# Edge loop: a third message buffer, one turn for both tiles' attributes, one vector part moved from ScalarE to VectorE

## The edit

The one-hots and the messages get three buffers in place of two. The edge attributes of both tiles, which lie 39 columns apart in the records, are turned by one transpose of 71 columns, and the first weight matrix is spread to fit, with zero rows for the columns between. Of the six scaled vector parts of a step ScalarE makes two (before: three) and VectorE four (before: three); the second matmul of the first tile is narrower by 128 columns.

```diff
+ATTRS = (TPS - 1) * REC + HID
...
-        c.w_f1 = sbuf(c, "w_f1", [TPS * HID, TPS * HID], F32, stack)
+        c.w_f1 = sbuf(c, "w_f1", [ATTRS, TPS * HID], F32, stack)
...
-    BY_ACT = ((0, 1), (0,))
+    BY_ACT = ((0,), (0,))
...
-    SLOTS = 8
+    SLOTS, RING = 8, 3
...
-        hot = sb("hot", [P, 2, TPS, P])
+        hot = sb("hot", [P, RING, TPS, P])
...
-               sb("messages", [P, TPS, SLOTS, MUL])[:])
+               sb("messages_1", [P, TPS, SLOTS, MUL])[:], sb("messages_2", [P, TPS, SLOTS, MUL])[:])
...
                 pool.wait_ge(weights_ready, u + 1)
-                freed(pool, sums_ready, u, 2)
+                freed(pool, sums_ready, u, RING)
                 nc.gpsimd.tensor_tensor(
-                    msg[b][:, :, 1:4, :], far[:, r, :, 4 * MUL:].rearrange("p k (m v) -> p k m v", m=3),
+                    msg[u % RING][:, :, 1:4, :], far[:, r, :, 4 * MUL:].rearrange("p k (m v) -> p k m v", m=3),
...
-                for k in range(TPS):
-                    last = nc.tensor.matmul(attr_ps[k * HID:k * HID + HID, :], c.recs[:, u * TPS + k, 0:HID],
-                                            c.ident[:], start=True, stop=True)
-                last.then_inc(turned, 1)
+                both = c.recs[:, u * TPS:u * TPS + TPS, :].rearrange("p k r -> p (k r)")
+                nc.tensor.transpose(attr_ps, both[:, 0:ATTRS], c.ident[:]).then_inc(turned, 1)
...
             def one_hot(u):
 
-                freed(dve, sums_ready, u, 2)
+                freed(dve, sums_ready, u, RING)
...
             def messages(u):
                 r = u % UNROLL
-                of = msg[u % 2]
+                of = msg[u % RING]
                 scaled = lambda m: far[:, r, :, m * MUL:(m + 1) * MUL]
                 dve.wait_ge(weights_ready, u + 1)
-                freed(dve, sums_ready, u, 2)
+                freed(dve, sums_ready, u, RING)
```

More of the change, by code:

```diff
@@ L1223, in _ @@
             for k in range(TPS):
-                sp.dma_start(c.w_f1[k * HID:k * HID + HID, k * HID:k * HID + HID], ins("W_f1")).then_inc(late_in, 16)
+                sp.dma_start(c.w_f1[k * REC:k * REC + HID, k * HID:k * HID + HID], ins("W_f1")).then_inc(late_in, 16)
             rows = c.far.rearrange("(b p) r -> p b r", p=P)
@@ L1455, in interaction_edges @@
         inner_t = c.pair[:, (NB + 8) * FB:(NB + 8) * FB + TPS, 0, :]
-        attr_t = c.pair[0:TPS * HID, (NB + 8) * FB + TPS, 0, :]
+        attr_t = c.pair[0:ATTRS, (NB + 8) * FB + TPS, 0, :]
         soft = sb("soft", [P, P])
@@ L1465, in interaction_edges @@
         sum_ps = psum(c, "sum_ps", [P, D], stack)
-        inner_ps, attr_ps, hid_ps = tail_ps[:, 0:SUP], tail_ps[0:TPS * HID, SUP:SUP + P], tail_ps[:, SUP + P:D]
+        inner_ps, attr_ps, hid_ps = tail_ps[:, 0:SUP], tail_ps[0:ATTRS, SUP:SUP + P], tail_ps[:, SUP + P:D]
         @block.sync
@@ L1572, in add_first @@
                 freed(pe, sums_added, u, 1)
-                of, n = msg[u % 2], 1 + len(BY_ACT[0])
-                nc.tensor.matmul(sum_ps[:], hot[:, u % 2, 0, :], of[:, 0, 0:FB, :], start=True, stop=False)
-                nc.tensor.matmul(sum_ps[:, 0:n * MUL], hot[:, u % 2, 0, :], of[:, 0, ADDED:ADDED + n, :], start=False,
+                of, n = msg[u % RING], 1 + len(BY_ACT[0])
+                nc.tensor.matmul(sum_ps[:], hot[:, u % RING, 0, :], of[:, 0, 0:FB, :], start=True, stop=False)
+                nc.tensor.matmul(sum_ps[:, 0:n * MUL], hot[:, u % RING, 0, :], of[:, 0, ADDED:ADDED + n, :], start=False,
                                  stop=False)
             def add_second(u):
-                of, n = msg[u % 2], 1 + len(BY_ACT[1])
-                nc.tensor.matmul(sum_ps[:, 0:n * MUL], hot[:, u % 2, 1, :], of[:, 1, ADDED:ADDED + n, :], start=False,
+                of, n = msg[u % RING], 1 + len(BY_ACT[1])
+                nc.tensor.matmul(sum_ps[:, 0:n * MUL], hot[:, u % RING, 1, :], of[:, 1, ADDED:ADDED + n, :], start=False,
                                  stop=False)
-                nc.tensor.matmul(sum_ps[:], hot[:, u % 2, 1, :], of[:, 1, 0:FB, :], start=False, stop=True) \
+                nc.tensor.matmul(sum_ps[:], hot[:, u % RING, 1, :], of[:, 1, 0:FB, :], start=False, stop=True) \
                     .then_inc(sums_ready, 1)
@@ L1641, in scale_firsts @@
                         at = R_SH + 1 + m
-                        last = nc.scalar.activation(msg[u % 2][:, k, ADDED + 1 + m, :], msg[u % 2][:, k, RAW, :],
+                        last = nc.scalar.activation(msg[u % RING][:, k, ADDED + 1 + m, :], msg[u % RING][:, k, RAW, :],
                                                     ACT.Copy, scale=c.recs[:, u * TPS + k, at:at + 1])
@@ L1661, in one_hot @@
             def one_hot(u):
-                freed(dve, sums_ready, u, 2)
+                freed(dve, sums_ready, u, RING)
                 for k in range(TPS):
                     t = u * TPS + k
-                    last = nc.vector.tensor_scalar(hot[:, u % 2, k, :], c.iota_tile[:, 0:P], c.i_local[:, t:t + 1], None,
+                    last = nc.vector.tensor_scalar(hot[:, u % RING, k, :], c.iota_tile[:, 0:P], c.i_local[:, t:t + 1], None,
                                                    ALU.is_equal)
```

## The program it belongs to

```python
s0 = jnp.concatenate([pd0, pd0, ip1], axis=-1)
...
w = ssp(edge_attr @ W_f1) @ W_f2 * (ssp(s0 @ W_s1) @ W_s2)
w1, w2, w3, w4 = jnp.split(w, 4, axis=-1)
x0e, x1e = split_irreps(x[edge_src])
sh0, sh1 = (edge_sh[:, 0], edge_sh[:, 1:4])
out0 = w1 * x0e * sh0[:, None] + w4 * (jnp.einsum('eum,em->eu', x1e, sh1) / jnp.sqrt(3.0))
out1 = w2[:, :, None] * x0e[:, :, None] * sh1[:, None, :] + w3[:, :, None] * x1e * sh0[:, None, None]
edge_feat = merge_irreps(out0, out1)
out = jax.ops.segment_sum(edge_feat, edge_dst, num_segments=old_x.shape[0])
```

## Baseline

| what | value |
|---|---|
| median of 3 runs | 1506.24 us (1505.31 to 1507.08) |
| profiled execution, own time | 1509.6 us |
| its span | 1507.8 us |
| PE, DVE busy in 1000 to 1100 us | 99.99 us, 99.49 us |
| ACT, POOL busy in 1000 to 1100 us | 80.23 us, 85.99 us |
| granted TensorE clock in 1000 to 1100 us | 1.00 |

### Its profile

How to read it: one execution, slowest core, us unless ns; L and a number is a source line. 1 busy time by engine, 2 the same in 40 slices (tenths; PEclk the granted TensorE clock), 3 DMA queues, 4 the chain that set the end, 5 groups by cost and what they waited for, 6 DMA issues and landing times. The chain is left out here.

```text
span 1507.8 us, 22349 instructions
## 1 busy us (share of the span) xinstructions
PE 1367.3 (91%) x6738; PEld 804.4 (53%) x6738; DVE 1111.6 (74%) x1995; ACT 781.6 (52%) x2004; POOL 708.4 (47%) x752
## 2 busy tenths in 40 slices
PE   5779899899999789999967799999999999985998
PEld 2345477744444549999865344444444444433443
DVE  8976489864405379999841699999999999985033
ACT  1245345400000249988734588878888788851100
POOL 0000299717771027100005788888888888830000
PEclk9889999989999789989779899999999999997999
DMA  8993000020000200500013544444444444401001
GB/s 236 61 158 113 1 2 1 1 52 15 15 16 4 112 5 16 83 1 1 1 38 105 186 154 147 143 156 140 151 148 141 158 140 150 146 7 64 1 14 42
DMA packets 100038, 117.82 MB, mean 78 GB/s; under 512 B 50122, under 2 KB 82314, under 8 KB 99922
## 3 DMA queue, kind: packets, MB, share of 16 engines
q1 hardware_dynamic: 83569, 44.83, 16.0%
q0 software_dynamic: 16352, 71.55, 14.7%
HBM read 96.02 MB, written 11.55 MB: 71 GB/s over the span
## 5 line engine op out<-in xcount | busy, mean ns | idle before, releaser
L637 POOL DMA_INDIRECT records<-recs,place_i x136 | 143.5, 1055 | 134.2 <-POOLq L891 55.2
L431 POOL TENSOR_SCALAR hot_i<-iota_row,il 128x128 f32<-128x128 bf16 x125 | 108.1, 882 | 179.9 <-DVE il L453 171.8
L1483 POOL DMA_INDIRECT far<-far_rows,far_node x150 | 167.2, 1115 | 45.7 <-issue 26.2
L1063 PE MATMUL sum_ps<-wx,early_weights 128*128 128x65 f32 x1024 | 137.9, 294 | 13.5 <-DVE early_weights L1095 13.5
L1063 PEld LDWEIGHTS sum_ps<-wx,early_weights 128*128 128x128 f32 x1024 | 135.6, 214 | 15.4 <-DVE early_weights L1095 15.3
L1631 ACT ACTIVATE far<-far,recs 128x128 f32<-128x128 f32 x450 | 138.6, 386 | 0.0
L759 PE MATMUL gcn_ps<-pair,hs 128*128 128x512 f32 x256 | 113.0, 605 | 3.2 <-DVE hs L834 3.2
L367 PE MATMUL perm_ps<-hot_high,hot_low 128*128 128x400 f32 x272 | 95.4, 514 | 18.6 <-ACT hot_high L237 18.6
L1528 PE MATMUL near_ps<-near_parts,hot_t 128*128 x450 | 89.1, 336 | 14.0 <-DVE hot_t L1658 13.9
L1620 ACT ACTIVATE pair<-f_ps,recs 128x256 f32<-128x256 f32 x150 | 72.1, 480 | 51.9 <-PE s_ps L1564 51.9
L530 PE MATMUL built_ps<-hot_i,hot_j 128*128 128x256 f32 x400 | 94.4, 379 | 0.0
(11 more groups left out here) (333 smaller groups left out, 3186.1 us busy)
## 6 DMA issues: line engine op xcount, KB each, us to landing
pair<-zeros SPq DMA_DIRECT2D x1, 8576.0 KB, 49.8
places<-local_rows SPq DMA_DIRECT2D x75, 64.0 KB, 3.8
s_all<-s_rows SPq DMA_DIRECT2D x8, 512.0 KB, 8.0
records<-empty_record SPq DMA_DIRECT2D x1, 2925.0 KB, 61.3
far<-far_rows,far_node POOLq DMA_INDIRECT x150, 4.5
recs<-in_edge_attr SPq DMA_DIRECT2D x1, 2176.0 KB, 26.5
records<-recs,place_i POOLq DMA_INDIRECT x136, 2.2
w_gcn<-in_L_gnn_W_gcn SPq DMA_DIRECT2D x2, 1024.0 KB, 8.0
```

The source lines that it names most:

```text
L431: nc.gpsimd.tensor_scalar(hot_i[:, g % 2, k, 1, :], c.iota_row[:], il[:, t + k:t + k + 1], None, ALU.is_equal).then_inc(hot_i_ready, 1)
L637: c.nc.gpsimd.indirect_dma_start(c.rows[:, :], bass.IndirectOffsetOnAxis(ap=c.place_i[:, t:t + 1], axis=0), c.recs[:, t, :], None).then_in ...
L1063: last = nc.tensor.matmul(sum_ps[b % 2][:, h // 4, at:at + DH + 1], prob_t[:, n % PS, k, :], wx[:, k, h, :], start=(k == 0), stop=(k == NB ...
L1483: nc.gpsimd.indirect_dma_start(far[:, u % UNROLL, k, :], None, c.far[:, :], bass.IndirectOffsetOnAxis(ap=far_node[:, t:t + 1], axis=0)) \
```

## Forecast, written ahead of the run

TensorE without idle time and a VectorE-GpSimd ring both fill the 6.72 us step; the ring grows to about 6.81 us while TensorE drops to 6.36. Over some 70 steps that is +6 to +7 us: 1513 us, range 1504 to 1521.

## Timing with the edit

New time over old: 1.0096, so slower.

The kernel after took 1520.61 us as the median of 4 runs (1519.73 to 1522.15), the kernel before 1505.78 us in the same comparison (4 runs, 1504.55 to 1507.08). The ratio is 1.0096, with a 95% interval of 1.0083 to 1.0108: 14.8 us slower.

What follows compares the result with a forecast made beforehand.

Steps and rivals of the forecast that it cites:

- the ring: Edge loop: VectorE and GpSimd hold each other through products and turned one-hots; a step goes from 6.72 to about 6.81 us.
- the price of the extra part: VectorE in the edge loop: one more scaled part inside the ring costs 0.87/3 = 0.29 us a step.
- The sum: Edge loop: ring from 6.72 to about 6.81 us a step, +6 to +7 us over some 70 undisturbed steps.
- the wait's return: GpSimd's product: the third buffer removes its 0.16 us wait for TensorE's sums, giving 0.1 to 0.18 us back.
- TensorE's gain: TensorE's edge-loop step: narrower second product saves 0.21 us, one turn 0.15 us; it drops to about 6.36 us and waits.
- The rival, an end near 1480 us: Edge loop: GpSimd's and VectorE's products separate, 0.8 us stall goes, TensorE's gain saves 27 us; chance of faster 0.18.

## Afterwards

### Why the prediction was wrong

The direction held, and so did the ring that was to cause it; the size did not, and one term had the wrong cause. Forecast were 1513 us and about +7 us, measured were 1520.61 us and +14.8 us.

The main cause of the loss: VectorE was given a fourth scaled vector part inside a ring (GpSimd's product, VectorE's product that is held by it, VectorE's parts and one-hots, GpSimd's inner products, GpSimd's product again), and that stretched the ring from about 6.5 us a step (6.50 in the first rounds of the kernel before, 6.52 with the part left on ScalarE) to 6.91 us, past the 6.72 us that TensorE had set. With that one line put back, and the third buffer and the single turn kept, the kernel took 1494.51 us; with that line changed alone in the kernel before, it took 1523.38 us, with a loop as long as that of the full change (510.93 against 510.73 us).

- **The step that failed: the price of the extra part.** The prediction put it at 0.29 us a step, a third of the 0.87 us that three parts take together. The step with four parts is 6.91 us against 6.52 with three and all else equal, so the price was 0.38 us. The medians of the start times divide it: 0.263 us for one more part, 0.099 us because the last part runs longer, 0.04 us because the first one-hot behind it starts its successor later, less 0.014 us at the handover to GpSimd. The 0.09 us too little, over 75 steps, is about 7 of the 7.6 us by which the forecast fell short.
- **The sum.** The prediction took the ring from 6.72 to 6.81 us, but its terms do not give that: 6.72 and 0.29, less the 0.1 to 0.18 us that it expected back from a wait, are 6.83 to 6.91 us, or 8 to 13 us over 70 steps. Its 6.81 us takes 0.2 us back, which is what was measured, but no term of it says so. That the upper end, 6.91 us, is the measured step is luck: there the part is priced 0.09 us too low and the wait's return 0.1 us too low.
- **The ring itself was read rightly.** VectorE's product of the first weights was said to be held until GpSimd's product ends, with VectorE 100% busy all the same. With GpSimd's product halved it took 699 ns in place of 1282. In the kernel after, it starts 0.44 to 1.50 us behind GpSimd's start and ends 0.55 us behind GpSimd's end in all 75 steps. The Trainium skill, "SBUF — State Buffer", sections "Who interferes with whom" and "SBUF: two separate sides", says that a VectorE instruction with two inputs in SBUF contends with a GpSimd instruction that reads SBUF, and that the one that starts later blocks fully. The traces agree that the end of the later one goes with the end of the other, and not with its own start; the 0.55 us from end to end are 0.15 us less than the product takes when it is free.
- **What the wait ahead of GpSimd's product gives back.** In the kernel before, GpSimd's product waited some 0.16 us a step for TensorE's sums. Forecast were 0.1 to 0.18 us back, and the fall from 6.72 to 6.52 us, with the part left on ScalarE, is 0.2. The prediction gave that to the third buffer, and this was wrong: with the part moved and two buffers kept the wait went away too, as TensorE then had slack, and the third buffer alone left the kernel at 1505.64 against 1506.40 us. TensorE's work had made the wait.
- **TensorE's gain.** Forecast were 0.36 us a step that would not show. With half of GpSimd's product left out, the step was 6.31 us with TensorE busy for 97.8 of 100 us, so TensorE's own step is at least 0.41 us under the 6.72 of before. In the kernel after none of it showed: TensorE idled 0.47 us a step.
- **The rival, an end near 1480 us,** asked that the products of GpSimd and VectorE fall apart in time once no buffer tied them to TensorE, so that TensorE's gain comes through. They did not: VectorE's product still took 1.28 us in the kernel after, against 0.70 when it is free. By the code GpSimd's inner products stay tied to VectorE's turned one-hots of the same round, and GpSimd idles 0.62 us ahead of them.

### What to carry to other kernels

An engine that shows 100% busy may be held inside an instruction: compare that instruction's length with a place where the suspected holder ends earlier, and look for a constant distance to the holder's end. Where one engine sets the step and a ring runs just under it, price an edit on the ring by the ring's own length (6.50 us here, seen in the first rounds before the other engine falls behind), since the slack of 0.2 us is all that it may cost for nothing. And a part moved off an engine with idle time (ScalarE had 20% here) onto one in the ring was paid in full in every step, at 0.38 us.

### What the runs showed of the hardware that was not expected

The same instruction takes longer at one point of GpSimd's far gather (its indirect DMA, two a step). VectorE's scaled parts in the kernel after, first in the last two steps of the loop, where no gather is left, then from 900 to 1300 us (one line's view: count, duration ns as min/median/max, first and last start us):

```profile
L1717 DVE SCALAR_TENSOR_TENSOR pair<-pair,recs x4: 344/344/344, 1347.9 to 1348.6; 128x128 f32<-128x128 f32 x4
L1717 DVE SCALAR_TENSOR_TENSOR messages<-messages,recs x4: 346/346/346, 1354.0 to 1354.8; 128x128 f32<-128x128 f32 x4
...
L1717 DVE SCALAR_TENSOR_TENSOR messages<-messages,recs x156: 340/344/447, 905.1 to 1299.9; 128x128 f32<-128x128 f32 x156
```

Without a gather all four take 344 to 346 ns; in the steady loop the median is the same and the longest 447. It is the last of the four that is long, at a median of 441 ns: it starts 0.31 us into GpSimd's second gather of the step. With three parts on VectorE, the two other edits kept, none took over 349 ns, as the last product stands in that place and is hardly longer (416 ns, against 411 in the kernel after). The run with half of GpSimd's product shifts the gather as a by-product: in 21 of its 75 steps the second gather starts 0.1 to 0.3 us ahead of the first part, and there the second part is the long one (median 440 ns, started 0.38 us or more into the gather), while the fourth has a median of 339 ns. So the long instruction goes with the place in the gather and not with the place among the parts. How the gather holds VectorE for these 0.1 us stays open, and no run moved the gather alone. The Trainium skill, "SBUF — State Buffer", section "Who interferes with whom", puts the generation of a gather's descriptors on the write side of the port that GpSimd and VectorE share, and calls it inferred; no run here shows which side it is.
